# Image attention with fourteen extra 128x256 products at two waits of TensorE

### What is the reference?

```python
h = conv_general_dilated(x, conv_w, window_strides=(4, 4), padding='VALID') + conv_b   # (4, 192, 16, 16)
tokens = h.reshape(4, 192, 256).transpose(0, 2, 1)
k = tokens @ k_w.T + k_b
v = tokens @ v_w.T + v_b
q = tokens @ q_w.T + q_b
attn = softmax(einsum('bnd,bmd->bnm', q, k) / sqrt(96), axis=2)
out = einsum('bnm,bmd->bnd', attn, v) @ proj_w.T + proj_b
h = concatenate([out, txt], axis=1)             # (4, 384, 192)
h = h + attention_2(layernorm(h))               # gated linear attention, 12 heads
h = h + experts(layernorm(h))                   # 8 experts, 2 for each token
```

### What does the change do?

A helper `fill(n)` issues n products of the fp16 identity (128x128, stationary) with itself, read twice over (128x256, moving), into the first 256 columns of bank 4. Nothing reads that bank before line 670 writes it anew. Eight of them are put between `values(1)` and `values(2)`, where TensorE waits for ScalarE's copy of bank 5, and six between `values(3)` and `prob_t(0)`, where it waits for the exponentials. The first eight are preceded by a wait for the identities.

```diff
+            def fill(n):
+
+                for _ in range(n):
+                    pe.matmul(bank[4][:, 0:2 * P].rearrange("p (a n) -> p a n", a=2), ident16[:], ident16[:].unsqueeze(1).broadcast_to([P, 2, P]), start=True, stop=True)
+
             scores(0)
             scores(1)
-            for i in range(B):
-                values(i)
+            values(0)
+            values(1)
+            pe.wait_ge(s_const_ready, 6)
+            fill(8)
+            values(2)
+            values(3)
+            fill(6)
             prob_t(0)
             prob_t(1)
```

### What did one profiled run look like?

The page is one execution under the profiler, slowest core; times in us unless marked ns, Lnnn a source line. Parts: engine busy times, 40 slices in busy tenths (PEclk is TensorE's granted clock), DMA queues, the critical chain, the costliest instruction groups (busy, mean ns, idle before and its releaser), DMA issues.

```text
span 311.9 us, 7415 instructions
## 1 busy us (share of the span) xinstructions
PE 241.0 (77%) x2435; PEld 173.0 (55%) x2436; DVE 213.9 (69%) x650; ACT 178.5 (57%) x418; POOL 114.9 (37%) x150
## 2 busy tenths in 40 slices
PE   2896977486675878898979987399999999999400
PEld 1365357243444556675667776147777677777300
DVE  2076777789998756867969999556566566566546
ACT  1167035167878989897897265045565456555222
POOL 5000005134453033030403031556768677773400
PEclk9999997569999799899899999569999999999955
DMA  6992001400000000303000021112122111110076
GB/s 173 301 246 55 2 1 30 172 1 1 3 0 3 0 2 2 104 2 103 3 2 30 14 64 49 35 48 61 61 62 72 47 62 54 42 38 32 5 243 211
DMA packets 13390, 19.01 MB, mean 61 GB/s; under 512 B 3451, under 2 KB 11138, under 8 KB 12850
## 3 DMA queue, kind: packets, MB, share of 16 engines
q1 hardware_dynamic: 10018, 13.90, 14.8%
q0 software_dynamic: 3024, 4.73, 5.1%
q10 hardware_dynamic: 320, 0.01, 0.1%
HBM read 14.69 MB, written 5.41 MB: 64 GB/s over the span
## 4 chain that ended last, share of the span: by engine, by line
PE 42%; DVE 25%; ACT 14%; DMA 6%; issue 6%; SPq 4%; POOL 1%; DVEq 0%; POOLq 0%; ACTq 0%
PE bank L989 4%; PE bank L1002 3%; PE bank L1004 3%; PE bank L1003 3%; DMA qk<-in_w1b 3%; PE bank L974 3%; DVE third_place L1426 3%; PE bank L978 2%; PE bank L976 2%; PE bank L977 2%; PE bank L975 2%; PE bank L960 2%; ACT at_half L1156 2%; DMA v<-y_rows 2%; PE bank L651 2%
## 5 line engine op out<-in xcount | busy, mean ns | idle before, releaser
L1239 ACT ACTIVATE qk<-bank 128x512 f32<-128x512 f32 x31 | 18.5, 597 | 49.6 <-PE bank L978 49.6
L564 POOL DMA_INDIRECT qk<-x_rows,tok_row x32 | 34.5, 1078 | 19.4 <-issue 8.8
L571 POOL DMA_INDIRECT y_rows<-qk,dst_row x31 | 31.4, 1011 | 20.2 <-DVE qk L1792 13.4
L1002 PE MATMUL bank<-wx,qk 128*128 x124 | 30.5, 246 | 0.6 <-DVE qk L1786 0.5
L1004 PE MATMUL bank<-wx,qk 128*128 x124 | 30.5, 246 | 0.0
L1003 PE MATMUL bank<-wx,qk 128*128 x124 | 30.5, 246 | 0.0
L1786 DVE COPY qk<-bank 128x512 f16<-128x512 f16 x31 | 13.2, 425 | 24.8 <-PE bank L989 24.8
L1476 DVE SCALAR_TENSOR_TENSOR at_half<-bank,at_half 128x384 f16<-128x384 f32 x48 | 25.1, 548 | 4.4 <-ACT at_half L1156 4.2
L1780 DVE TENSOR_TENSOR qk<-qk 128x512 f16<-128x512 f32 x31 | 21.4, 692 | 7.9 <-ACT qk L1240 7.9
L1156 ACT ACTIVATE at_half<-bank 128x384 f16<-128x384 f32 x48 | 21.3, 511 | 2.8 <-PE bank L802 2.8
L989 PEld LDWEIGHTS bank<-ident,qk 128*128 128x128 f16 x248 | 16.6, 99 | 7.7 <-DVE qk L1780 1.1
(11 more groups left out here) (317 smaller groups left out, 706.2 us busy)
## 6 DMA issues: line engine op xcount, KB each, us to landing
early<-in_w SPq DMA_DIRECT2D x4, 768.0 KB, 4.6
qk<-in_w1a SPq DMA_DIRECT2D x2, 1024.0 KB, 6.2
qk<-in_w1b SPq DMA_DIRECT2D x4, 512.0 KB, 10.2
x_rows<-xr SPq DMA_DIRECT2D x4, 288.0 KB, 2.3
v<-y_rows SPq DMA_DIRECT2D x4, 288.0 KB, 4.9
qk<-y_rows SPq DMA_DIRECT2D x4, 288.0 KB, 5.3
out<-hr SPq DMA_DIRECT2D x4, 288.0 KB, 2.7
at_half<-in_wq SPq DMA_DIRECT2D x1, 704.0 KB
```

The lines of the kernel that those rows point to most:

```text
L564: pool.indirect_dma_start(xg[:, i % 4, :], None, x2_dram, bass.IndirectOffsetOnAxis(ap=tok_row[:, i:i + 1], axis=0), bounds_check=NTOK - 1 ...
L571: pool.indirect_dma_start(y_dram, bass.IndirectOffsetOnAxis(ap=dst_row[:, i:i + 1], axis=0), ye[:, i % 4, :], None, bounds_check=2 * NTOK ...
L1002: pe.matmul(o_, actT[:, k, 0, c], w[:, W2H + d:W2H + d + D], start=(m == 0), stop=False)
```

### How fast was the old version?

| | us |
|---|---|
| median of 3 runs | 314.09 |
| lowest, highest | 311.51, 314.11 |
| the profiled execution, its device time | 313.65 |
| span of the profiled execution, first to last instruction | 311.9 |
| TensorE busy in it (products) | 241.0 |
| VectorE busy | 213.9 |
| ScalarE busy | 178.5 |
| GpSimd busy | 114.9 |

### Did it help?

New time over old: 0.9915, so faster.

The changed kernel took 311.64 us (median of 20 executions, 309.65 to 315.52), the kernel before, timed beside it, 314.04 us (20 executions, 311.19 to 315.35). The ratio is 0.9915, with a 95% interval of 0.9886 to 0.9944: faster by 0.85%, within the 1% I had named as what can hardly be told from no change, but clear of it here. The ratio leaves out, as if disturbed, six executions of the changed kernel between 314.4 and 315.5 us, and the ratios further down leave out four of after_again and one each of fill_0_6 and onecol_shallow; they belong to the longer of the two groups described next, so means over all executions are given too. Here these are 312.34 against 313.83 us, 0.5%.

A forecast was written before the change was run, and what follows sets the result against it. TensorE, at its lower clock, was taken to bound 29.0 to 41.7 us, then VectorE. 313.65 + 0 for fills - 3.3 for the earlier rise = 310.35; 310.8 against the median; stated 310.5, range 307.9 to 314.1.

The forecast's parts named there:

- Cost of the fills: TensorE's waits before `values(2)` and the transposes: eight fills cost between -0.1 and +0.1 us, taken as 0; six cost 0.
- Rival 5: TensorE ahead of `values(2)`: the fills' weight loads do not overlap and no rise comes; 1.8 us slower, 315.5 us; chance 0.09.
- The clock before 41 us is the lower one, whatever the page prints: TensorE up to about 41 us runs at 1.2 GHz, then 2.4 GHz to 48 us, read from matmul durations.
- What the upper level saves: Lines 670 and 673 save 2.8 us, two small products about 0.1; maxima of image 2 2.9 to 3.6 earlier, taken 3.3.
- cap of 3.6: VectorE's idle time before its row maxima at 41.76 us limits any TensorE gain to about 3.6 us.
- rival 3: The rise comes in the middle of line 670, or a later level is lost: half of 2.8 us, 312.2; chance 0.10.
- I expect the upper level from about 31 us on: TensorE's clock rises when the transposes end, after fills and transposes over the full array; the forecast case, chance 0.50.
- rival 1: The clock does not rise at the fills because of the 0.4 us pause before the transposes: 313.9 us; chance 0.17.
- Shallow or narrow ones do not: On TensorE, full-size products close together stand before clock rises; 49-row or one-column products do not; no size given.
- Transposes count: Transposes on TensorE do not keep the clock down, read from 1.46 us of them before a rise at 133.3 us.
- rival 2: The clock does not rise at the fills because transposes count for little: 313.9 us; chance 0.08.
- Nothing tied to absolute time after 53.6: After 53.6 us no load is awaited, so the gain stays, with 1.2 us allowed for spells at clock 0.50.

The follow-up runs named there:

- after_again: The changed kernel once more, without an edit, against the kernel before: 312.11 us, ratio 0.9931.
- fill_0_6: The changed kernel with only the six fills before the transposes, the eight left out: 311.62 us, ratio 0.9936 to the kernel before.
- onecol_shallow: Changed kernel with eight fills at both places and one-column products 32 rows deep: 312.21 us, ratio 0.9949 to the kernel before.
- pad: Scores and values of all four images made 128 rows deep with zero rows: ratio to the kernel before 0.9880 with the change's fills, 0.9960 with none.
- after: The changed kernel itself, eight and six fills, against the kernel before: 311.64 us, ratio 0.9915.
- fill_shallow: The changed kernel with the same fourteen fills 32 rows deep instead of 128: 314.02 us, ratio 1.0015 to the kernel before.
- pad_8_6: The changed kernel with its fills, scores and values made 128 rows deep with zero rows: 309.38 us, ratio 0.9880 to the kernel before.

### Why was the prediction right or wrong?

- **The range and the likeliest case.** 311.64 lies in 307.9 to 314.1; 310.5 was 1.1 us too low. Of the cases "faster", "same", "slower" it came out in "same" by my own bound of 1%, which I had given 0.44. That the median moved by 2.4 us is in part luck of the measure: the share of short executions went from under to over one half, and the median went with it from one group into the other. Over all 20 executions of each the gain is 1.5 us.
- **Cost of the fills: right.** 0 as stated; `values(2)` and the transposes start in their old distance, in after_again at 24.70 and 29.09, and eight fills start 0.21 us apart. Rival 5 falls. For the first wait the sum fitted eight fills into 1.62 us, by the one execution profiled; the other executions had 1.2 us or more besides.
- **The clock before 41 us is the lower one, whatever the page prints: right.** The page prints nines there in after_again too, while line 680 speeds up in its middle.
- **What the upper level saves: right where it happens.** I took 3.3 of a cap of 3.6; measured 3.6, since the level stayed up through `himg(0)`. The rise came 1.6 us later than I said, inside line 680 as in rival 3, and that line took 2.78 us and not 2.1; but line 683 still ended at 35.2 us, just as VectorE was done with line 1330, so that nothing of the cap was lost. GpSimd's end and line 1390 moved as worked out.
- **The step that failed: "I expect the upper level from about 31 us on", as though every execution did the same.** By the count of short executions it happens in about six of ten of the changed kernel (20 of 32), and it happened in about three of ten of the kernel before (13 of the 49 beside them). So the forecast's 3.3 us is the price of a share of a third to two fifths of the executions: 1.2 us, where the means of these executions lie 1.1 us apart. I had seen the spread of 2.6 us over three runs and put it under rival 1, at 0.17, as a doubt about the changed kernel; it was the two groups of the kernel before, and it belonged in the sum.
- **"Shallow or narrow ones do not" stand before rises: half right.** Shallow ones do not (pad against after, fill_shallow). Narrow ones 64 to 128 rows deep seem to help (the profiles of after_again and onecol_shallow). With the transposes they are the likely reason why the kernel before had early rises at all, which my reading excluded.
- **Transposes count: right** (fill_shallow's profile), rival 2 falls. Rival 1, no rise for the pause of 0.4 us (0.3 by the starts measured), is what the long group looks like, and with two more fills in the pause that group vanished; that the pause was the reason is not shown.
- **"Nothing tied to absolute time after 53.6": half right.** No load was, but the spells at 0.50 do not shift with the program, and one fell on a fuller stretch.

### What carries over to other kernels?

Before pricing a change that works on TensorE's clock, look at all the times of the kernel before: two groups can mean that the clock's rise is already a matter of chance; the change then moves a share of the executions, which a median shows as all or nothing. Fill a wait to its end, and with products as deep in rows as the array: 32 rows brought nothing here. Where TensorE waits for a copy, ask also what that copy waits for: the shortest kernel here is the one in which a load's wait was moved out of ScalarE's way, though with zero rows and ten fills besides.

### What did the runs show of the hardware that I had not expected?

The depth in rows of a product goes with the rise: the same fills gave 20 short executions of 32 with 128 rows and 3 of 12 with 32. Its width seems not to: with fp32 products of one stationary column, 64 to 128 rows deep, the rise came at 32.6 us (after_again), and with 32 rows, behind the same work, not before 39.3 (onecol_shallow). Transposes have a part in it: in fill_shallow's profile they stand ahead of a rise at 32.7 us with no other full-size product near. Rows of zeros count as depth: with 79 zero rows added the rise came at 18.7 us (pad_8_6), where 10 us of equally busy 49-row products had brought none. And the fills themselves are nearly all zeros, identity times identity, and worked. The column of the granted clock reads 1.00 until the first fall in each profile here (48.0 us in the kernel before), the stretch ahead of the first rise included, so there only the lengths of equal products tell the level.
